# Sending only the routed tokens through the first mixture-of-experts layer of a four-layer cross-attention kernel

## The chip, the cores and the metric

The kernel runs on one core of a Trainium2 chip. The metric is the device time in microseconds (us) of one execution. One further execution was recorded by the hardware profiler; its rows are quoted below. TensorE is PE in them, its weight loads PEld, VectorE DVE, ScalarE ACT, GpSimd POOL, and the queue from which SyncE starts transfers SP or SPq.

## What is computed

Four layers, each an attention sublayer and a feed-forward sublayer, are applied to x of 1024 tokens (4 x 256) by 128 features in fp32. Each sublayer's output, times a tanh gate, is added to x. The change concerns the first layer's feed-forward sublayer: 9 experts, hidden width 352, of which every token uses two.

```python
logits = jnp.einsum('bsh,he->bse', x, Wr)
topk_w, topk_idx = jax.lax.top_k(softmax(logits), 2)
topk_w = topk_w / jnp.sum(topk_w, axis=-1, keepdims=True)
cw = zeros((T, E)).at[arange(T)[:, None], idxf].add(wf)
gate = jax.nn.silu(jnp.einsum('th,ehi->tei', xf, Wg))
hidden = gate * jnp.einsum('th,ehi->tei', xf, Wu)
out = jnp.einsum('tei,eih,te->th', hidden, Wd, cw)
```

## The kernel before

The eight sublayers are numbered 0 to 7 (0 is the first attention, 1 the first feed-forward sublayer, 3, 5 and 7 the later ones). The tokens are cut in two halves, u0 and u1, of 512 tokens (four tiles of 128), each with four PSUM banks of its own, so the two halves are independent but for the engines and queues that they share. Every sublayer is written as a generator whose `yield` ends a phase, once for each engine. The string ORDER (L58) is one list of the characters 0 and 1 (and t and f for the quantisation of weights on VectorE); `weave` walks it on every engine and runs the next phase of the half that is named. So each engine's queue, SP's and POOL's too, has a fixed order, and an instruction that waits holds up all that stands behind it, of both halves. Semaphores alone tie the engines together.

Sublayer 1 (`experts` with L = 1, L634, L986, L1340) computes all 9 experts for all 512 tokens of a half, in 27 steps: each step is one chunk of one expert (128, 128 and 96 of the 352 hidden columns), a gate matmul and an up matmul of 512 columns (L675, L678), a silu on ScalarE (L1003), a product on VectorE (L1375). After the three chunks of an expert come 12 down matmuls of 128 columns (L649), and VectorE adds the result times the combine weight `cw` to X, four instructions (L1352). The weight is zero for the seven experts that a token does not use. It has 31 phases; sublayer 0 has 38: norm, projections, 32 steps of two heads (indices 3 to 34 on TensorE, with three tail phases after them).

Sublayer 7 (`l3_ffn`) already dispatches its one expert a token: ranks by small matmuls with a triangular matrix (L854), places on VectorE (L1611 to L1625), four indirect DMAs on POOL that scatter the normalised rows to `xs_rows` in HBM (L479), SP loads back of `xs_rows` in blocks of 128 slots (L377), transposes (L870), 8 home blocks and 3 overflow blocks whose experts' weights SP fetches by a register (L385 to L387), SP stores to `ys_rows` (L404), and four indirect gathers on POOL (L487) before VectorE adds to X (L1668). The rsqrt of every normalisation is one POOL instruction (L461).

SP issues all loads at the start. Then, in this order and ahead of every phase of `weave`: the weights of sublayers 4 to 6 when the last weights of sublayer 3 are transposed (L347), and sublayer 7's weights into the place of sublayer 1's (`w_big`) when both halves are through sublayer 1 (L359, L360).

## Time and profile before

| | us |
|---|---|
| three runs, median (lowest to highest) | 638.09 (635.26 to 639.11) |
| the profiled execution | 635.17 |
| its span, first to last instruction | 633.5 |

The profiled execution ran 1.7 us longer than its span and 2.9 us shorter than the median. Its mean granted TensorE clock was 0.899 of full speed. A busy share of 82% for TensorE is a mean over stages that differ.

### The profile page before, as it was taken

Reading aid. Unit: us, or ns where it says so; the run is one execution under the profiler, and the core shown is the slowest. Engines: PE = TensorE matmul, PEld = TensorE weight load, DVE = VectorE, ACT = ScalarE, POOL = GpSimd, SP = SyncE. Lnnn points to the kernel's source line nnn. Section 1 sums busy time; section 2 is a strip of 40 time slices with the busy share of each in tenths; the row PEclk is TensorE's granted clock in tenths of the full one; section 3 lists DMA queues with packets and bytes.
Section 4 is the critical chain, followed back from the end, with each engine's and each line's share of the span. In section 5 each row is a group of like instructions: output and inputs, shape, how many; then the busy total and the mean of one; then the engine's idle time right before and its main releaser. Section 6 shows DMA issues by size and latency. Waiting matters only on the chain.

```text
span 633.5 us, 8969 instructions
## 1 busy us (share of the span) xinstructions
PE 519.1 (82%) x3055; PEld 410.7 (65%) x3055; DVE 400.3 (63%) x1253; ACT 241.5 (38%) x665; POOL 41.6 (7%) x62
## 2 busy tenths in 40 slices
PE   5599989995998999999998887785787553687791
PEld 4499979995665666767677766574565242657791
DVE  3687896778477665573666786698456888326211
ACT  2255543542222232435532525235243213455460
POOL 3000000001000000000000010000001011101222
PEclk9799997996899999999999997899687775789797
DMA  3882000000000000000306200000000000500432
GB/s 98 259 280 86 3 1 1 2 1 2 0 1 1 1 0 1 2 0 2 97 2 182 84 2 0 2 1 1 0 1 1 0 1 5 170 1 19 137 107 73
DMA packets 36500, 25.70 MB, mean 41 GB/s; under 512 B 2819, under 2 KB 33638, under 8 KB 36454
## 3 DMA queue, kind: packets, MB, share of 16 engines
q1 hardware_dynamic: 35942, 24.07, 12.9%
q0 software_dynamic: 512, 1.05, 0.5%
q8 instruction: 25, 0.41, 0.3%
q14 instruction: 21, 0.17, 0.1%
HBM read 21.18 MB, written 3.93 MB: 40 GB/s over the span
## 4 chain that ended last, share of the span: by engine, by line
PE 56%; DVE 23%; issue 6%; POOL 4%; DMA 4%; SPq 3%; ACT 2%; POOLq 0%; DVEq 0%
PE ps L498 50%; PE ps L586 3%; POOL rstd L461 3%; SPq L310 2%; DVE st L1166 2%; DVE xs L1145 2%; DVE XN L1150 1%; DVE X L1352 1%; DVE qm L1150 1%; DVE qm L1145 1%; DVE tmp L1145 1%; ACT big L941 1%; DMA rowv<-in_L_xattn_b 1%; PE ps L540 1%; POOL xs_rows L479 1%
## 5 line engine op out<-in xcount | busy, mean ns | idle before, releaser
L498 PE MATMUL ps<-XNT,w_big 128*128 128x512 f32 (+1 forms) x216 | 100.4, 604 | 1.9 <-DVE big L1145 1.9
L498 PE MATMUL ps<-FB,qm 128*128 128x128 f32 (+1 forms) x256 | 62.3, 370 | 6.6 <-DVE FD L1145 6.6
L498 PEld LDWEIGHTS ps<-XNT,w_big 128*128 128x128 f32 (+1 forms) x216 | 37.8, 184 | 41.1 <-issue 38.0
L1003 ACT ACTIVATE qm<-ps 128x512 f32<-128x512 f32 (+1 forms) x54 | 32.4, 602 | 75.6 <-PE ps L498 75.5
L1352 DVE SCALAR_TENSOR_TENSOR X<-ps,cw,X 128x128 f32<-128x128 f32 x144 | 40.3, 343 | 32.5 <-PE ps L498 32.4
L498 PEld LDWEIGHTS ps<-w_big,big 128*128 128x128 f32 (+1 forms) x432 | 54.9, 193 | 8.4 <-issue 8.2
L498 PE MATMUL ps<-w_big,big 128*128 128x128 f32 (+1 forms) x432 | 58.4, 277 | 0.1
L461 POOL TENSOR_TENSOR rstd<-veps,neg_half 128x4 f32<-128x4 f32 x22 | 22.2, 1011 | 533.2 <-DVE veps L1149 449.7
L978 ACT ACTIVATE big<-ps,nmx 128x128 f32<-128x128 f32 (+1 forms) x88 | 36.2, 416 | 46.1 <-DVE nmx L1149 45.4
L498 PEld LDWEIGHTS ps<-FC,big 128*128 128x128 f32 x384 | 52.4, 207 | 0.5 <-issue 0.5
L498 PE MATMUL ps<-FC,big 128*128 128x8 f32 x384 | 50.7, 253 | 0.0
L498 PE MATMUL ps<-w2t,big 128*128 128x128 f32 x312 | 43.2, 297 | 8.4 <-DVE X L1352 5.0
L1271 DVE TENSOR_REDUCE sc<-ps 128x2 f32<-128x256 f32 (+1 forms) x64 | 35.5, 554 | 22.1 <-PE ps L498 21.8
L498 PEld LDWEIGHTS ps<-w2t,big 128*128 128x128 f32 x312 | 41.5, 210 | 11.7 <-issue 6.0
L498 PEld LDWEIGHTS ps<-FB,qm 128*128 128x128 f32 x256 | 42.3, 208 | 9.7 <-issue 7.5
L1145 DVE TENSOR_TENSOR big<-ps,qm 128x512 f32<-128x512 f32 (+1 forms) x38 | 25.9, 687 | 21.1 <-PE ps L498 13.7
L1256 DVE COPY big<-ps 128x256 f32<-128x256 f32 (+1 forms) x64 | 35.6, 557 | 0.4 <-PE ps L586 0.4
L1008 ACT ACTIVATE big<-ps,w1s 128x512 f32<-128x512 f32 x36 | 23.7, 695 | 27.5 <-PE ps L498 27.5
L586 PE MATMUL ps<-ident,big 128*128 128x128 f32 x132 | 22.7, 282 | 8.9 <-DVE big L1256 8.9
L1150 DVE TENSOR_SCALAR XN<-X,mv,rstd 128x128 f32<-128x128 f32 x64 | 17.8, 341 | 18.0 <-POOL rstd L461 18.0
L978 ACT ACTIVATE tmp<-ps,nmx 128x128 f32<-128x128 f32 (+1 forms) x40 | 16.4, 416 | 32.6 <-DVE nmx L1149 32.4
L1145 DVE TENSOR_TENSOR qm<-ps,qm 128x512 f32<-128x512 f32 (+1 forms) x18 | 12.4, 686 | 25.7 <-PE ps L498 17.1
(301 smaller groups left out, 916.3 us busy)
## 6 DMA issues: line engine op xcount, KB each, us to landing
w_big<-in_L_ffn_W SPq DMA_DIRECT2D x16, 256.0 KB, 5.4
w12n<-in_L_ffn_W SPq DMA_DIRECT2D x9, 256.0 KB, 3.8
w_big<-in_L_ffn_Wg SPq DMA_DIRECT2D x9, 176.0 KB, 3.1
w_big<-in_L_ffn_Wu SPq DMA_DIRECT2D x9, 176.0 KB, 3.2
xs_rows<-big SPq DMA_DIRECT2D x2, 704.0 KB, 8.9
w_big<-in_L_ffn_Wd SPq DMA_DIRECT2D x9, 128.0 KB, 3.1
w12n<-in_L_ffn_expert_w SPq DMA_DIRECT2D x1, 1024.0 KB, 6.3
big<-xs_rows SPq DMA_DIRECT2D x4, 256.0 KB, 3.0
```

The source lines that it names most:

```text
L310: sp.dma_start(dst, src).then_inc(S(what), 16)
L461: nc.gpsimd.tensor_tensor(rstd[:, k, :], veps[:, k, :], neg_half[:, :], ALU.pow).then_inc(S("rstd"), 1)
L498: return nc.tensor.matmul(o, l, r, start=start, stop=stop)
L586: last = nc.tensor.transpose(bk(u, 2)[:, b, :], probs(u, s)[:, P * b:P * (b + 1)], ident[:, :])
L978: last = nc.scalar.activation(probs(u, s)[:, n * j:n * (j + 1)], bank(u, s % 2)[:, n * j:n * (j + 1)], ACT.Exp, bias=nmx[:, u, 2 * (s % 2) ...
L1003: nc.scalar.activation(qm[0:k, u, s % 2, :], bank(u, 2 * s % 3)[0:k, :], ACT.Silu).then_inc(S(f"g{u}"), 1)
L1008: nc.scalar.activation(hidden(u, s % (2 * nk)), bank(u, s % 3), ACT.Silu, scale=w1s[:, 0, 2 * n + j:2 * n + j + 1]).then_inc(S(f"h{u}"), 1)
L1145: return nc.vector.tensor_tensor(o, x, y, op)
L1150: return nc.vector.tensor_scalar(o, x, s1, s2, op0, op1)
L1256: nc.vector.tensor_copy(big[:, u, 2 + s % 2, 0:w], bank(u, 2)[:, 0:w]).then_inc(S(f"pt{u}"), 1)
L1271: step(nc.vector.tensor_reduce(m, bank(u, s % 2)[:, 0:2 * n].rearrange("p (j k) -> p j k", j=2), AX, ALU.max))
L1352: last = nc.vector.scalar_tensor_tensor(out=xt, in0=bk(u, 3)[:, t, :], scalar=cw[:, tok(t, u), n:n + 1], in1=xt, op0=ALU.mult, op1=ALU.add)
```

## The change

Sublayer 1 gets functions of its own (`l0_ffn` on every engine). The tokens' rows are scattered twice (once for each of the two experts) into `xs_rows`: 9 home blocks of 128 slots, one for each expert, and 7 overflow blocks whose owners are worked out on the chip. A block is three uniform chunks of 128 hidden columns, the third being columns 224 to 351 with zero rows in the down weights for the 32 columns that are computed twice: 3 gate, 3 up and 3 down matmuls of 128 columns. SP fetches the overflow blocks' weights into a ring of three places for each half, taken from buffers that are free there. ScalarE copies four blocks' outputs at a time out of bank 3; SP stores them to `ys_rows`; POOL gathers the rows twice; VectorE adds 2 x 4 tiles to X. Sublayer 1 has 27 phases in place of 31, and ORDER is a new string: u0 enters sublayer 1 at its position 67 (73 before), u1 at 90 (97). The two blocks of loads that stood ahead of `weave` on SP now stand in it: sublayer 7's weights behind u1's last store, those of sublayers 4 to 6 behind u0's turning of sublayer 3's weights. Helpers are shared with sublayer 7 (`ranks`, `order`, `places`, `owners`), and the constants are resized from 8 to 9.

```diff
-J3 = 3
-B3 = E3 + J3
+J0, J3 = 7, 3
+B0, B3 = E0 + J0, E3 + J3
+LAST0 = I0 - 2 * P
...
+    "pe": """ct_ps k0_ps v0_ps xT0_ps q0_ps qt_ps   xT1_ps lg1_ps rk1_ps   xT2_ps r_ps s2_ps mrow_ps mb_ps at2a_ps at2b_ps hc_ps hq_ps y2_ps
...
 ORDER = """
-01001100101010010110100100100101010011001t0101010110t01010101010010110101011tt0100100000tt0001000100
-10tt0t00000011001t00tt11011010101010101101t01t0101010100110101000100100f10010100010101f001010100100f
-1111110010010010110110101101101101100100101100110110010110110101110001111110110111010101101001010011
-110000101110100011011111111111111
+01010100110101001100100100101010010010010010010101001000t0101101011010101011t111t1010000001010110000
+00t0111110111t10t1tt0100t10t111tt1101010101t1t000010100101000100010010f00101001111010010010011101000
+11010f001001f010100110011010110111001000110101010101011010101110111101011010101101110010010110000011
+0100001011111111111111011
 """
 
...
+        ways = [[(FA[:, HC * u:HC * u + I0], FB[:, HC * u:HC * u + I0]) for u in range(2)],
+                [(xs[:, 0:I0], xm[:, 0:I0]), (w4f[:, 0:I0], w4f[:, I0:2 * I0])],
+                [(w6f[:, 0:I0], w6f[:, I0:2 * I0]), (w4f[:, 2 * I0:3 * I0], wm1f[:, 0:I0])]]
+        sparew = [[ways[i][u] + (buf[:, HC * u:HC * u + 3 * P].rearrange("p (k d) -> p k d", k=3),)
+                   for i, buf in enumerate((FC[:, :, :].rearrange("p t d -> p (t d)"), FD, tmp[:, :, :].rearrange("p a c -> p (a c)")))] for u in range(2)]
+        xs_rows = [nc.dram_tensor(f"xs_rows{u}", [B0 * P, P], F32).ap() for u in range(2)]
+        ys_rows = [nc.dram_tensor(f"ys_rows{u}", [B0 * P, P], F32).ap() for u in range(2)]
...
+        GROUPS0 = ((0, 4), (4, 8), (8, 12), (12, B0))
...
+        def lanes(u, b, i):
+            return bank(u, (2 * b + i) % 3)[:, 0:3 * P]
+        def gated(u, b):
+            return big2[:, u, HC * (b % 2):HC * (b % 2) + 3 * P]
...
+                load(w0d[P - LAST0:P, e, 2, :], a["L0_ffn_Wd"][e, 2 * P:I0, :], f"ld_e0_{e}")
...
-            if on(3):
-                sp.wait_ge(S("wt_ps"), prep[3][-1][0] + 1)
...
-            if on(1):
-                sp.wait_ge(S("down0"), E0)
-                sp.wait_ge(S("down1"), E0)
...
+            def over0(u, j):
+                wg, wu, wd = sparew[u][j % 3]
+                if j >= 3:
+                    sp.wait_ge(S(f"dn_{u}"), E0 + j - 2)
+                e = sp.value_load(ej[0:1, u, j:j + 1], min_val=0, max_val=E0 - 1)
+                sp.dma_start(wg, a["L0_ffn_Wg"][bass.ds(e, 1)].rearrange("o p i -> (o p) i")).then_inc(S(f"ow{u}_{j % 3}"), 16)
+                sp.dma_start(wu, a["L0_ffn_Wu"][bass.ds(e, 1)].rearrange("o p i -> (o p) i")).then_inc(S(f"ow{u}_{j % 3}"), 16)
+                down = a["L0_ffn_Wd"][bass.ds(e, 1)].rearrange("o i d -> (o i) d")
+                sp.dma_start(wd[:, 0:2, :], down[0:2 * P, :].rearrange("(k p) d -> p k d", p=P)).then_inc(S(f"ow{u}_{j % 3}"), 16)
+                sp.dma_start(wd[P - LAST0:P, 2, :], down[2 * P:I0, :]).then_inc(S(f"ow{u}_{j % 3}"), 16)
+            def store0(u, g):
+                b0, b1 = GROUPS0[g]
+                sp.wait_ge(S(f"y_{u}"), g + 1)
+                sp.dma_start(ys_rows[u].rearrange("(b p) d -> p b d", p=P)[:, b0:b1, :], tokens_in(u)[:, b0:b1, :]).then_inc(S(f"ys{u}"), 16)
+            def l0_ffn(L, u):
+                yield
+                yield
+                yield
+                sp.wait_ge(S(f"scattered{u}"), 2 * 16 * HT)
+                for g, (b0, b1) in enumerate(GROUPS0):
+                    sp.dma_start(tokens_in(u)[:, b0:b1, :], xs_rows[u].rearrange("(b p) d -> p b d", p=P)[:, b0:b1, :]).then_inc(S(f"xs{u}_{g}"), 16)
+                yield
+                need(sp, "ej1", u)
+                for j in range(3):
+                    over0(u, j)
+                yield
+                for _ in GROUPS0:
+                    yield
+                for b in range(B0):
+                    if b >= 5 and b % 4 == 1:
+                        store0(u, b // 4 - 1)
+                    if 3 <= b - 7 < J0:
+                        over0(u, b - 7)
+                    yield
+                store0(u, 3)
+                if u == 1:
+                    for v in range(2):
+                        sp.wait_ge(S(f"dn_{v}"), E0)
+                    for e in range(E3):
+                        load(w3a[:, e, :], a["L3_ffn_W1"][e], f"ld_e3_{e}")
+                        load(w3b[:, e, :, :], a["L3_ffn_W2"][e].rearrange("(k p) d -> p k d", p=P), f"ld_e3_{e}")
+                yield
+                yield
+            def l1_ffn(L, u):
+                for _ in prep_phases(L):
+                    yield
+                if u == 0:
+                    sp.wait_ge(S("wt_ps"), prep[3][-1][0] + 1)
+                    for i, n in enumerate("hcqkvo"):
...
@@ gpsimd @@
+            def l0_ffn(L, u):
+                rsqrt()
+                yield
+                yield
+                yield
+                need(pool, "pos1", u)
+                pool.wait_ge(S("zeroed"), 32)
+                for k in range(2):
+                    for t in range(HT):
+                        nc.gpsimd.indirect_dma_start(xs_rows[u], bass.IndirectOffsetOnAxis(ap=pos[:, u, HT * k + t:HT * k + t + 1], axis=0),
+                                                     XN[:, tok(t, u), :], None).then_inc(S(f"scattered{u}"), 16)
+                for _, _, wd in sparew[u]:
+                    nc.gpsimd.memset(wd[0:P - LAST0, 2, :], 0.0).then_inc(S(f"pad{u}"), 1)
+                yield
+                for _ in range(1 + len(GROUPS0) + B0):
+                    yield
+                yield
+                pool.wait_ge(S(f"ys{u}"), 64)
+                for k in range(2):
+                    for t in range(HT):
+                        nc.gpsimd.indirect_dma_start(picked(u, k)[:, t, :], None, ys_rows[u],
+                                                     bass.IndirectOffsetOnAxis(ap=pos[:, u, HT * k + t:HT * k + t + 1], axis=0)).then_inc(S(f"yg{u}"), 16)
+                yield
...
@@ tensor @@
+            def l0_ffn(L, u):
+                yield
+                turn_x(1, u)
+                yield
+                pe.wait_ge(S("ld_r"), 16)
+                yield from ranks(1, u, E0, w_r0[:, :])
+                for g, (b0, b1) in enumerate(GROUPS0):
+                    pe.wait_ge(S(f"xs{u}_{g}"), 16)
+                    if g == 3:
+                        need(pe, "ej1", u)
+                    for b in range(b0, b1):
+                        last = nc.tensor.transpose(bk(u, g)[:, b - b0, :], tokens_in(u)[:, b, :], ident[:, :])
+                    last.then_inc(S(f"tp{u}"), 1)
+                    yield
+                def up(b):
+                    pe.wait_ge(S(f"tx{u}"), {0: 2, 1: 3}.get(b, 4))
+                    if b < E0:
+                        pe.wait_ge(S(f"ld_e0_{b}"), 64)
+                    else:
+                        pe.wait_ge(S(f"ow{u}_{(b - E0) % 3}"), 64 * ((b - E0) // 3 + 1))
+                    wg, wu = (w0g[:, b, :], w0u[:, b, :]) if b < E0 else sparew[u][(b - E0) % 3][0:2]
+                    if b >= 2:
+                        pe.wait_ge(S(f"h_{u}"), b - 1)
+                    for i, (w, ready) in enumerate(((wg, "gt"), (wu, "up"))):
+                        if i and b:
+                            pe.wait_ge(S(f"g_{u}"), b)
+                        for j in range(3):
+                            f0 = min(P * j, I0 - P)
+                            last = mm(lanes(u, b, i)[:, P * j:P * (j + 1)], w[:, f0:f0 + P], tokens_t(u)[:, P * b:P * (b + 1)])
+                        last.then_inc(S(f"{ready}_{u}"), 1)
+                def down(b):
+                    if b == 0:
+                        pe.wait_ge(S(f"tx{u}"), 4)
+                    if b == E0:
+                        pe.wait_ge(S(f"pad{u}"), 3)
+                    if b >= 4 and b % 4 == 0:
+                        pe.wait_ge(S(f"y_{u}"), b // 4)
+                    pe.wait_ge(S(f"h_{u}"), b + 1)
+                    for j in range(3):
+                        w = w0d[:, b, j, :] if b < E0 else sparew[u][(b - E0) % 3][2][:, j, :]
+                        last = mm(bk(u, 3)[:, b % 4, :], gated(u, b)[:, P * j:P * (j + 1)], w, j == 0, j == 2)
+                    last.then_inc(S(f"dn_{u}"), 1)
+                for b in range(B0):
+                    up(b)
+                    if b:
+                        down(b - 1)
+                    yield
+                down(B0 - 1)
+                yield
+                yield
...
@@ scalar @@
+            def l0_ffn(L, u):
+                yield
+                take_x(1, u)
+                yield
+                need(act, "rd1", u)
+                made(nc.scalar.activation(sc[:, u, 8:12, 0:1], sc[:, u, 8:12, 0:1], ACT.Exp), "re1", u)
+                yield
+                yield
+                yield
+                for g, (b0, b1) in enumerate(GROUPS0):
+                    act.wait_ge(S(f"tp{u}"), g + 1)
+                    copy(tokens_t(u)[:, P * b0:P * b1], bank(u, g)).then_inc(S(f"tx{u}"), 1)
+                    yield
+                def take_out(g):
+                    act.wait_ge(S(f"dn_{u}"), 4 * g + 4)
+                    copy(tokens_in(u)[:, 4 * g:4 * g + 4, :], bk(u, 3)).then_inc(S(f"y_{u}"), 1)
+                for b in range(B0):
+                    act.wait_ge(S(f"gt_{u}"), b + 1)
+                    if b >= 2:
+                        act.wait_ge(S(f"dn_{u}"), b - 1)
+                    nc.scalar.activation(gated(u, b), lanes(u, b, 0), ACT.Silu).then_inc(S(f"g_{u}"), 1)
+                    if b >= 5 and b % 4 == 1:
+                        take_out(b // 4 - 1)
+                    yield
+                take_out(3)
+                yield
+                yield
...
@@ vector @@
+            def places(L, u, E, hots, fi):
+                need(dve, f"rk{L}_ps", u)
...
+                for k, hot in enumerate(hots):
+                    step(tt(own, slot, hot, ALU.mult))
+                    step(nc.vector.tensor_reduce(base[:, :, 0], own, AX, ALU.add))
+                    last = nc.vector.scalar_tensor_tensor(out=pos[:, u, HT * k:HT * (k + 1)], in0=fi[:, :, k], scalar=float(P), in1=base[:, :, 0],
+                                                          op0=ALU.mult, op1=ALU.add)
...
+            def l0_ffn(L, u):
+                made(norm_x(1, u), "xn1", u)
+                yield
+                yield
+                lgs, m8, fi = order(1, u, E0)
+                hots = scratch(u, 376, HT, E0), scratch(u, 412, HT, E0)
+                for k in range(2):
+                    last = tt(hots[k], *is_expert(E0, fi[:, :, k:k + 1], HT), ALU.is_equal)
+                step(last)
+                made(tt(ohb[:, u, 0:HT, 0:E0], hots[0], hots[1], ALU.add), "oh1", u)
+                d = sc[:, u, 8:12, 0:1]
+                made(tt(d, m8[:, :, 1:2], m8[:, :, 0:1], ALU.subtract), "rd1", u)
+                yield
+                at = places(1, u, E0, hots, fi)
+                yield
+                owners(1, u, E0, J0, at)
+                need(dve, "re1", u)
                 w = sc[:, u, 12:16, 8:12]
-                if L == 1:
-                    step(tt(oh_, it, fi[:, :, 1:2].to_broadcast([P, HT, E]), ALU.is_equal))
-                    step(ts(w[:, :, 0:1], d[:, :, 0:1], 1.0, None, ALU.add))
-                    step(nc.vector.reciprocal(w[:, :, 1:2], w[:, :, 0:1]))
-                    step(ts(w[:, :, 1:2], w[:, :, 1:2], gate, None, ALU.mult))
-                    step(tt(w[:, :, 2:3], w[:, :, 1:2], d[:, :, 0:1], ALU.mult))
-                    step(tt(oh_, oh_, w[:, :, 2:3].to_broadcast([P, HT, E]), ALU.mult))
-                    step(tt(ce, ce, w[:, :, 1:2].to_broadcast([P, HT, E]), ALU.mult))
-                    made(tt(ce, ce, oh_, ALU.add), f"cw{L}", u)
-                else:
-                    step(nc.vector.tensor_reduce(w[:, :, 0:1], d[:, :, 0:E], AX, ALU.add))
-                    step(nc.vector.reciprocal(w[:, :, 1:2], w[:, :, 0:1]))
-                    step(ts(w[:, :, 1:2], w[:, :, 1:2], gate, None, ALU.mult))
-                    step(ts(half(cw, u)[:, :, 0:1], w[:, :, 0:1], 0.0, gate, ALU.mult, ALU.add))
-                    made(tt(ce, ce, w[:, :, 1:2].to_broadcast([P, HT, E]), ALU.mult), f"cw{L}", u)
-            def experts(L, u):
-                E, ks, pair, s0, n0 = MOE[L]
-                nk = len(ks)
+                step(ts(w[:, :, 0:1], d, 1.0, None, ALU.add))
+                step(nc.vector.reciprocal(w[:, :, 1:2], w[:, :, 0:1]))
+                step(ts(half(cw, u)[:, :, 0:1], w[:, :, 1:2], tg[:, 4:5], None, ALU.mult))
+                made(tt(half(cw, u)[:, :, 1:2], half(cw, u)[:, :, 0:1], d, ALU.mult), "cw1", u)
+                yield
+                for _ in GROUPS0:
+                    yield
+                for b in range(B0):
+                    dve.wait_ge(S(f"g_{u}"), b + 1)
+                    dve.wait_ge(S(f"up_{u}"), b + 1)
+                    tt(gated(u, b), lanes(u, b, 1), gated(u, b), ALU.mult).then_inc(S(f"h_{u}"), 1)
+                    yield
+                yield
+                need(dve, "cw1", u)
+                for k in range(2):
+                    dve.wait_ge(S(f"yg{u}"), 2 * 16 * HT)
+                    for t in range(HT):
+                        xt = X[:, tok(t, u), :]
+                        last = nc.vector.scalar_tensor_tensor(out=xt, in0=picked(u, k)[:, t, :], scalar=cw[:, tok(t, u), k:k + 1], in1=xt, op0=ALU.mult, op1=ALU.add)
+                    if k == 0:
+                        step(last)
+                made(last, "x1", u)
+                yield
...
```

## Rows read from the trace of the kernel before

**Rows 1.** The page: busy time of the engines over the span.

```profile
PE 519.1 (82%) x3055; PEld 410.7 (65%) x3055; DVE 400.3 (63%) x1253; ACT 241.5 (38%) x665; POOL 41.6 (7%) x62
```

**Rows 2.** Windows by stage: busy time, instructions; then granted clock, DMA share, GB/s.

```profile
140.00:157.00 17.00, 10.30 (x53) 8.92 (x54) 13.25 (x49) 3.22 (x15) 2.01 (x2) 0.70 0.00 0
...
157.00:340.00 183.00, 180.89 (x930) 123.37 (x929) 112.82 (x357) 64.08 (x131) 4.03 (x4) 0.98 0.04 11
...
452.00:633.50 181.50, 119.89 (x696) 96.75 (x696) 89.62 (x308) 68.79 (x168) 23.70 (x24) 0.79 0.16 45
```

**Rows 3.** The chain of 255 to 345 us: start, duration, what.

```profile
306.99 33.69 PE ps L498 x208
```

**Rows 4.** Instructions on the tile w_big: duration min/median/max in ns, first and last start.

```profile
L498 PE MATMUL ps<-w_big,big x432: 272/275/421, 171.6 to 614.9; 128*128 128x128 f32 x116, 96*128 96x128 f32 x28
...
L498 PE MATMUL ps<-XNT,w_big x216: 590/592/1201, 160.3 to 332.4; 128*128 128x512 f32 x72, 128*96 128x512 f32 x36
...
L498 PE MATMUL ps<-w_big,qm x128: 273/275/275, 179.6 to 328.3; 128*128 128x128 f32 x64, 96*128 96x128 f32 x64
...
L498 PEld LDWEIGHTS ps<-qm,w_big x128: 190/192/337, 550.7 to 612.1; 128*128 128x128 f32 x128
```

**Rows 5.** Timeline of TensorE, 289 to 300 us: start, duration of the run, line.

```profile
291.12 2.84 PE L498 MATMUL ps<-w_big,big 128*128 128x128 f32 x24
...
293.80 1.48 PE L513 MATMUL ps<-ident,w12n 128*128 128x128 f32 x12
...
295.11 1.88 PE L498 MATMUL ps<-XNT,w_big 128*96 128x512 f32 x4
```

**Rows 6.** Timeline, u1's way into sublayer 7, 575 to 603 us.

```profile
575.64 0.86 DVE L1166 BATCH_NORM_STATS2 st<-X 128x6 f32<-128x128 f32 x4
...
578.89 0.95 PE L531 MATMUL ps<-ident,XN 128*128 128x128 f32 x4 [0.86 <-DVE XN L1150]
...
583.50 0.18 PE L498 MATMUL ps<-ohb,tri_b 128*128 128x8 bf16 x1 [1.81 <-DVE ohb L1145]
...
586.25 0.16 DVE L1625 SCALAR_TENSOR_TENSOR pos<-sc,FB 128x4 uint32<-128x4 f32 x1
...
590.58 0.96 POOL L479 DMA_INDIRECT xs_rows<-XN,pos  x1 [0.30 <-issue]
...
592.82 1.48 SPq L377 DMA_DIRECT2D big<-xs_rows  x3
...
595.65 2.91 PE L870 MATMUL ps<-ident,big 128*128 128x128 f32 x11 [3.16 <-DMA big<-xs_rows]
...
598.60 0.58 ACT L1113 ACTIVATE qm<-ps,colv 128x384 f32<-128x384 f32 x1 [0.26 <-PE ps L870]
```

**Rows 7.** Timeline, u1's way out of sublayer 7, 618 to 633.5 us.

```profile
620.27 0.56 DVE L1145 TENSOR_TENSOR big<-ps,w2t 128x384 f32<-128x384 f32 x1 [4.30 <-PE ps L498]
...
623.23 0.94 POOL L487 DMA_INDIRECT tmp<-ys_rows,pos  x1 [11.27 <-DMA ys_rows<-big]
...
626.97 0.95 POOL L487 DMA_INDIRECT tmp<-ys_rows,pos  x1 [0.30 <-issue]
...
629.56 1.14 DVE L1668 SCALAR_TENSOR_TENSOR X<-tmp,cw,X 128x128 f32<-128x128 f32 x4 [8.74 <-DMA tmp<-ys_rows,pos]
```

**Rows 8.** SP's issues, two fetches by a register, and a load's landing (page).

```profile
544.47 0.38 SPq L385 DMA_DIRECT2D w12n<-in_L_ffn_W  x1
...
546.66 0.34 SPq L385 DMA_DIRECT2D w12n<-in_L_ffn_W  x1
...
w_big<-in_L_ffn_Wg SPq DMA_DIRECT2D x9, 176.0 KB, 3.1
```

**Rows 9.** The chain of 40 to 56 us, two pieces a period of four attention steps apart.

```profile
43.03 1.87 PE ps L498 x13
...
50.08 1.87 PE ps L498 x13
```

**Rows 10.** Windows: u0's sublayer 4 from its norm to its last addition to X.

```profile
363.40:392.10 28.70, 23.00 (x118) 17.68 (x115) 21.49 (x79) 10.05 (x26) 2.01 (x2) 0.88 0.00 1
```

380 lines of the change are left out of this document (175 added, 205 removed).

## The prediction

> **What bounds the kernel now.** I read the page first. TensorE is busy 82% of the span [rows 1], but that is a mean, so I read the windows by stage next. From 157 to 340 us, where sublayer 1 of both halves lies with sublayer 2 and the start of 3, TensorE is busy 180.9 of 183 us at a clock of 0.98, while VectorE has 112.8 and ScalarE 64.1 [rows 2]. The chain says the same: 33.7 us of it at a stretch are matmuls [rows 3]. So in this stage time is TensorE's work. From 452 us on TensorE is busy 119.9 of 181.5 us at 0.79 [rows 2]: there the halves wait on each other's short steps. The change works in the first stage.
>
> **What it removes.** Sublayer 1's gate and up matmuls are the 216 instructions on XNT and w_big (two for each fp32 matmul: 2 halves x 27 steps x 2 x 2). Its down matmuls are 432: the 432 on w_big and big, less sublayer 7's 128, and the 128 on w_big and qm [rows 4]. The recorded duration of one is latency; what counts is the pace. Four of 512 columns take 1.88 us, the last of them 0.59, so one starts every 0.43; 24 of 128 columns take 2.84, the last 0.28, so one every 0.11 [rows 4, 5]. Removed: 216 x 0.43 = 92.9 and 432 x 0.11 = 47.5, together 140.4 us.
>
> **What it adds on TensorE.** 2 halves x 16 blocks x 9 matmuls x 2 = 576 instructions of 128 columns x 0.11 = 63.4 us; 32 transposes at 0.11 (12 take 1.48 us [rows 5]) = 3.5; 30 tiny rank matmuls, about 1.1 at a pace of 0.04 (from the start at 583.50 [rows 6] sublayer 7's 15 are over in about 0.55). Together 68.0. TensorE is 72.4 us lighter.
>
> Would small matmuls be held by their weights? A weight load of this shape is recorded with 0.19 us [rows 4], yet 128-column instructions, each with a load of its own, follow every 0.11 [rows 5], in proportion to the columns. The row decides for 0.11. The Trainium skill (TensorE: Matmul & The Clock Gate, section Back-to-back issue gap) states that in a real stream both operations set the spacing, about 81 ns at 128 columns where the columns alone give 56. By that ratio the 63.4 would be 92; the trace has no such excess.
>
> **What it adds beside TensorE.** Each half makes two trips through HBM; sublayer 7 shows their rows. Way in: from the norm's first instruction (575.64) to the places 10.6 us; the last of four scatters starts at 590.58, 4.3 later; 2.2 to SP's load, 2.8 to the first transpose [rows 6]. Eight scatters at POOL's pace of 1.25 [rows 7] add 5.0, so 10.6 + 4.3 + 5.0 + 2.2 + 2.8 = 25 us; the second rank list adds three steps on VectorE, some 0.6, which I leave in the rounding. Way out: a copy of the last blocks 0.6, then 2.4 to POOL, 3.7 for four gathers, 2.6 to VectorE [rows 7], 5.0 for four more, 2 x 1.14 for the additions: 16.6; the next norm up to its first transpose is 3.2 [rows 6], so 20 us. VectorE drops 54 products of 512 columns and 72 additions for 32 products of 384 (0.56 [rows 7]) and 16 additions, and is no bound. POOL gets 32 issues of some 0.96 [rows 6], 31 us, beside the 41.6 that it is busy now [rows 1].
>
> **What covers these trips** I read from the new ORDER.
> - u0's way in (positions 67 to 84) stands beside u1's last attention steps, indices 29 to 37 and what is left of 28. Four steps take 7.05 us, 1.76 each [rows 9]. Six steps (10.6), three light tail phases (2.5), the rest of step 28 and the own turn and logits of u0 (4) cover 17 of 25: **8 bare**. Bounds: 3, if VectorE falls behind on attention, and 15.
> - u1's logits and ranks (94, 95) are adjacent, with nothing between; VectorE's ordering lies bare, 1.8 [rows 6]: **2**. u1's scatters lie under seven blocks of u0 (96 to 103), 18 x 0.11 = 2.0 us each, 14 us and part of the next ones; I take nothing.
> - Ring: a fetch is 2.2 us between experts for three transfers [rows 8], 2.6 for four, and 3.1 to land: 5.7. For overflow blocks 3 to 6 it starts when the place's last user is down, with one block (2 us) between. u0's are interleaved with u1's blocks. u1's (133 to 142) meet u0's way out, 20 us, under which lie seven blocks of u1, 14 us: 6 bare. Both together **7**, bounds 4 and 18.
> - u1's way out has only u0's sublayer 2 and the turning of sublayer 3's weights beside it. The nearest row of such a chain is u0's sublayer 4: 28.7 us with TensorE 5.7 idle, although the other half worked beside it [rows 10]. I take 8 for sublayer 2 and 4 for the turning: **12**, bounds 6 and 22.
> - In step 5, 9 and 13 the down matmul waits for ScalarE's copy of bank 3, which is queued behind the silu of the block just begun: about 0.2 + 0.58 [rows 6] + 0.6, against 0.66 of up matmuls. Six times 0.8: **5**, bounds 0 and 8.
> - The clock: at 140 to 157 us, with TensorE busy 10.3 of 17, the granted clock is 0.70, so part of it was at the lower of the two levels [rows 2]. After three bare stretches I take 3.4 us at half the pace, 1.7 each: **5**, bounds 0 and 12.
>
> SP's moved blocks: u1's last store now has sixteen loads behind it (at rows 8's 0.4 us an issue some 7 us), and u0's later loads behind these; they are needed three sublayers on, so nothing.
>
> **The sum.** 633.5 - 72.4 + 8 + 2 + 7 + 12 + 5 + 5 = 600 us of span; plus 1.7 for the execution, 602; the median stood 2.9 above the profiled run, so 604.6. After sublayer 3 I count nothing either way: the halves run closer together, so less matmul work covers u0's sublayers 4 and 5, but u1's end comes sooner after u0's.
>
> **The rivals.**
> - Nearly all is kept. The cover holds at the lower bounds: 3 + 1 + 4 + 6 = 14: 633.5 - 72.4 + 14 + 4.6 = 580. For it: the 0.98 clock and the 1% idle before. Against: queues that are now tied to transfers.
> - Mostly given back: the upper bounds (15 + 2 + 18 + 22 + 8 + 12 = 77) would eat everything; two thirds of the way from 39 to them, 64, gives 630.
> - **Slower: the trips lie bare.** Place: the in-order queues of TensorE and POOL in both halves. If every phase of the other half stands behind the waiting one, the trips cost 2 x (14.3 + 16.6), the way in counted from the places, so 62, with 5.7 for two ring fetches a half, 23 more: 85 against 72.4, or 651 with the usual 4.6 on top. It decides from the point where more than 72 us are uncovered. Against it: 62 us of the other half's blocks and attention stand between by ORDER.
> - **Paced by the weights.** Were each 128-column instruction as long as its 0.19 us load, the 576 would take 109 in place of 63: 46 back, 650. The rows of the same shape speak against it [rows 4, 5]. The rule of the Trainium skill cited above is of this kind.
> - No effect, the end being set elsewhere: sublayer 1 would have to be off the chain, and rows 2 and 3 exclude that for both halves.
>
> **Chances.** The forecast (585 to 618) 0.50; nearly all kept (below 585) 0.14; mostly given back (618 to 631.7) 0.19; within 1% 0.08; slower 0.09, of which 0.08 the trips and 0.01 the weights. One per cent, 6.4 us, is about what a measurement of this kernel can tell from no change. So faster 0.83. The range 580 to 636 leaves out about 0.07 below and 0.13 above.
>
> **What would show it.** The removed group of 512-column instructions gone; 576 of 128 columns at 0.11 us, TensorE's total near 447 plus clock losses; the first transposes of u0 some 25 us after its norm, with 8 us idle before them; POOL's 16 issues a half at 1.25; u1's last up matmuls near 250 us, where they were at 332.4 [rows 4]; idle TensorE under 12 us between u1's last down matmul and u0's third sublayer. I am wrong if the trips' waits sum to over 50 us, if a fetch through the ring takes far more than 5.7, or if the stretch after sublayer 3, which I left alone, grows or shrinks by over 15.

## The result

The changed kernel takes 606.42 us (median, 604.85 to 610.55) where the kernel before took 638.35 beside it: ratio 0.9529, interval 0.9497 to 0.956, so 4.7% faster. Its profiled execution has a span of 603.1 us at a mean granted clock of 0.852; before it was 633.5 at 0.899. The sum had said 600 of span and 604.6 of median.

The page of the changed kernel, busy time of the engines and the line of the granted clock in 40 slices; the first answers [rows 1]:

```profile
PE 470.0 (78%) x3045; PEld 406.8 (67%) x3045; DVE 373.2 (62%) x1207; ACT 230.7 (38%) x656; POOL 74.9 (12%) x101
...
PEclk9799999976667999986969999798796785698796
```

TensorE's recorded work fell from 519.1 to 470.0, by 49.1 us, and its idle time rose from 114.4 to 133.1, by 18.7: together the 30.4 us of span. The sum had made the same 30 or so of other parts, 72.4 less work and 41 given back. The lower of the clock's two levels is half of the upper, so twice (1 - mean clock) times the span is the time spent there: 2 x 0.101 x 633.5 = 128 us before, 2 x 0.148 x 603.1 = 179 after. Half of these 51 us is 25, about the 23 us by which the fall in recorded work is short of 72.4.

Windows of the changed kernel, the stretches of [rows 2] and three more: length, busy time (instructions) of TensorE, its weight loads, VectorE, ScalarE, GpSimd, then granted clock, DMA share, GB/s.

```profile
140.00:157.00 17.00, 16.11 (x98) 14.00 (x98) 12.84 (x62) 4.78 (x20) 1.25 (x2) 0.70 0.00 1
157.00:340.00 183.00, 155.10 (x1066) 142.16 (x1067) 103.45 (x357) 64.74 (x154) 38.06 (x44) 0.86 0.36 108
452.00:603.00 151.00, 102.21 (x620) 84.30 (x620) 72.71 (x264) 57.82 (x143) 22.56 (x23) 0.75 0.19 54
157.00:186.00 29.00, 25.75 (x145) 24.23 (x146) 18.95 (x69) 9.99 (x27) 10.25 (x13) 0.69 0.38 111
...
209.00:262.00 53.00, 44.38 (x359) 42.30 (x358) 27.46 (x83) 13.90 (x28) 8.81 (x9) 0.95 0.55 160
262.00:307.00 45.00, 33.20 (x196) 29.30 (x196) 24.20 (x73) 16.43 (x63) 9.73 (x10) 0.80 0.46 141
```

The stretch 157 to 340 is the finding in one row. Before, TensorE was busy 180.9 of 183 us at 0.98 [rows 2]. Now it is busy 155.1 at 0.86: it is no longer the bound, and what it does goes slower. VectorE with 103.5 of 183 isn't the bound as a share either. What is left, as the wait list below suggests, are chains of short steps from engine to engine.

How the halves moved, by the end of the last addition to X (timeline of VectorE):

| end of | before | after | gained |
|---|---|---|---|
| u0's sublayer 1 | 252.1 | 257.2 | -5.1 |
| u1's sublayer 1 | 339.1 | 288.9 | 50.2 |
| u0's sublayer 3 | 362.6 | 351.5 | 11.1 |
| u1's sublayer 3 | 448.1 | 412.8 | 35.4 |
| u1's sublayer 6 | 575.1 | 544.0 | 31.1 |
| u0's sublayer 7 | 614.8 | 586.6 | 28.2 |
| u1's sublayer 7 | 630.7 | 600.4 | 30.3 |

u1 leaves sublayer 1 earlier by 50 us, and 20 of these are gone by the end. But u0 leaves it 5 us later: the new order lets u1 catch up at u0's cost. The mean gain of the two halves is 23 us at the end of sublayer 1, 23 at the end of sublayer 3 and 29 at the end of sublayer 7. So between sublayers 1 and 3 the halves trade (u1 loses 15, u0 gains 16), and in the mean nothing is lost behind sublayer 1: what is missing of the 72.4 us is missing by then.

The pace of the small matmuls is as the rows of before had it. Timeline of TensorE at full clock, where u0's last blocks alternate with u1's: start, duration of the run, shapes, number.

```profile
237.14 0.83 PE L591 MATMUL ps<-w_big,big 128*128 128x128 f32 x6
237.81 0.83 PE L591 MATMUL ps<-FC,big 128*128 128x128 f32 x6
238.48 1.50 PE L591 MATMUL ps<-qm,w_big 128*128 128x128 f32 x12
239.82 0.83 PE L591 MATMUL ps<-w_big,big 128*128 128x128 f32 x6
```

From 237.14 to 239.82 stand 24 instructions of 128 columns, 0.112 us each, although each has a weight load of its own ([rows 5]: 24 in a run of 2.84).

u0's way in, timeline of TensorE and of GpSimd (in brackets the idle time before, and what ended it):

```profile
169.16 2.87 PE L591 MATMUL ps<-FC,big 128*128 128x8 f32 x12
171.88 3.51 PE L755 MATMUL ps<-ident,big 128*128 128x128 f32 x16
```

```profile
156.75 1.18 POOL L549 DMA_INDIRECT xs_rows<-XN,pos  x1 [13.14 <-DVE pos L1497]
158.24 0.96 POOL L549 DMA_INDIRECT xs_rows<-XN,pos  x1 [0.30 <-issue]
...
165.87 0.95 POOL L549 DMA_INDIRECT xs_rows<-XN,pos  x1 [0.30 <-issue]
```

Eight scatters start every 1.27 to 1.5 us, over 9.1. The first transposes come 31 us after the norm (at 141.05 in VectorE's timeline), not 25. Most of the excess lies ahead of the first scatter, which starts 15.7 us after the norm where 10.6 was read from sublayer 7. Yet no idle time stands right before the transposes: u1's attention filled it, at a clock of 0.50 (from 157 to 175). The 16 transposes take 3.51 us, 0.22 each where twelve took 1.48 at full clock [rows 5].

What TensorE waited for from 167 to 310 us (line waited at, what ended the wait: us in all, times, longest):

```profile
PE ps L591 <- issue: 3.9, 2, 3.2
PE ps L624 <- DVE XN L1303: 3.5, 3, 1.8
PE ps L591 <- ACT big L1045: 2.2, 6, 0.4
PE ps L591 <- DVE sc L1638: 2.2, 1, 2.2
PE ps L591 <- DVE ohb L1298: 2.2, 1, 2.2
...
PE ps L755 <- DMA big<-xs_rows: 1.6, 3, 0.9
```

Only 1.6 us are waits for the blocks coming back from memory. The 3.9 stand ahead of blocks whose weights come through the ring (the profile names no releaser for them), the 2.2 at ohb are u1's ranks, the 2.2 at ACT big the six copies behind the silu. So the question is not which trip lies bare, but why 72 us less work on the engine that set the pace gave 30.

### The profile page after: what moved, and what is told of

It is laid out like the page before. It is cut to its first block, busy times and chain, and to the rows that moved or that the text cites. A ratio compares the mean times of both kernels' runs of the same rounds, so it can differ in the third digit from the quotient of the medians.

```text
span 603.1 us, 9084 instructions
## 1 busy us (share of the span) xinstructions
PE 470.0 (78%) x3045; PEld 406.8 (67%) x3045; DVE 373.2 (62%) x1207; ACT 230.7 (38%) x656; POOL 74.9 (12%) x101
## 4 chain that ended last, share of the span: by engine, by line
PE 42%; DVE 28%; issue 10%; POOL 7%; DMA 6%; SPq 3%; ACT 3%; POOLq 0%; DVEq 0%
PE ps L591 35%; PE ps L679 4%; POOL rstd L530 3%; SPq L332 2%; DVE xs L1298 2%; DVE X L1565 2%; DVE st L1319 2%; DVE XN L1303 2%; PE ps L633 1%; DMA big<-xs_rows 1%; DMA ys_rows<-big 1%; DMA rowv<-in_L_xattn_b 1%; DMA xs_rows<-XN,pos 1%; POOL qm L560 1%; POOL xs_rows L549 1%
## 5 line engine op out<-in xcount | busy, mean ns | idle before, releaser
L591 PE MATMUL ps<-FB,qm 128*128 128x256 f32 (+1 forms) x256 | 64.8, 381 | 7.7 <-DVE FD L1298 7.7
L591 PE MATMUL ps<-FC,big 128*128 128x8 f32 (+1 forms) x420 | 57.9, 260 | 0.9 <-ACT big L1045 0.8
L591 PE MATMUL ps<-qm,w_big 128*128 128x128 f32 x344 | 48.2, 293 | 0.5 <-ACT big L1140 0.5
L591 PEld LDWEIGHTS ps<-qm,w_big 128*128 128x128 f32 x344 | 45.3, 209 | 1.1 <-ACT big L1140 0.7
L1298 DVE TENSOR_TENSOR big<-ps,big 128x384 f32<-128x384 f32 x32 | 17.7, 555 | 33.2 <-PE ps L591 33.1
L591 PE MATMUL ps<-w_big,big 128*128 128x128 f32 x236 | 34.0, 286 | 2.8 <-ACT big L1045 1.5
L1140 ACT ACTIVATE big<-ps 128x384 f32<-128x384 f32 x32 | 15.6, 491 | 50.7 <-PE ps L591 50.5
L591 PEld LDWEIGHTS ps<-w_big,big 128*128 128x128 f32 x236 | 30.5, 200 | 3.8 <-ACT big L1045 2.2
L679 PEld LDWEIGHTS ps<-ident,big 128*128 128x128 f32 x132 | 17.3, 156 | 16.1 <-issue 14.1
L1565 DVE SCALAR_TENSOR_TENSOR X<-ps,cw,X 128x128 f32<-128x128 f32 x72 | 20.2, 342 | 12.0 <-PE ps L591 11.9
```

Source lines behind the costliest of these rows:

```text
L591: return nc.tensor.matmul(o, l, r, start=start, stop=stop)
L679: last = nc.tensor.transpose(bk(u, 2)[:, b, :], probs(u, s)[:, P * b:P * (b + 1)], ident[:, :])
L1140: nc.scalar.activation(gated(u, b), lanes(u, b, 0), ACT.Silu).then_inc(S(f"g_{u}"), 1)
L1298: return nc.vector.tensor_tensor(o, x, y, op)
L1565: last = nc.vector.scalar_tensor_tensor(out=xt, in0=bk(u, 3)[:, t, :], scalar=cw[:, tok(t, u), n:n + 1], in1=xt, op0=ALU.mult, op1=ALU.add)
```

## The experiments

Theory 1: TensorE's work fell as computed, and part of it went back through the granted clock; the trips are covered. Theory 2: trips and ring waits lying bare gave the gain back. All ratios are to the kernel before on the same chip, whose median was 635.6 to 637.0 us. The first four kernels below shared a chip. Differences of later ones to the changed kernel's 606.4 compare medians from different chips and can be off by some 1 us or more; the ratios say by how much.

**The changed kernel again**, as the measure for the others.

> The changed kernel itself, beside the others on one chip. Both theories: 603 to 610 us, ratio to the kernel before 0.950 to 0.956; it is the number that the next kernels are compared with.

606.36 us, 0.95 (0.9445 to 0.9555). Its profiled execution was one of the longer, 608.7 us. Windows 125 to 155 of the first profile and of this one, a stretch that begins ahead of anything that the change reaches but the order:

```profile
125.00:155.00 30.00, 22.83 (x155) 20.86 (x154) 22.39 (x86) 7.32 (x30) 2.01 (x2) 0.78 0.00 1
```

```profile
125.00:155.00 30.00, 25.57 (x139) 23.40 (x138) 20.33 (x76) 6.29 (x26) 2.01 (x2) 0.58 0.00 1
```

The same program, 0.78 and 0.58, and 155 against 139 instructions done. So the clock of a stretch differs from one execution to the next, and u0's scatters start 2.4 us later in the second (159.2 against 156.75). Single traces are compared below with that in mind.

**Without the trips.**

```diff
-  indirect_dma_start(xs_rows[u], ... XN ...)      # 8 scatters a half
-  dma_start(tokens_in(u)[:, b0:b1, :], xs_rows[u] ...)
-  transpose(bk(u, g)[:, b - b0, :], tokens_in(u)[:, b, :], ident)
+  transpose(bk(u, g)[:, b - b0, :], XN[:, tok(b % 4, u), :], ident)
-  store0(u, g); indirect_dma_start(picked(u, k) ... ys_rows[u])
-  wait yg; in0=picked(u, k)[:, t, :]
+  wait y_ >= 4; in0=tokens_in(u)[:, 4 * k + t, :]
```

> Leaves out the trips through memory in the first layer's FFN sublayer: no scatter, no loads of blocks, no stores, no gathers. The transposes read four norm tiles over and over, and VectorE adds the first eight result blocks, so every matmul, copy and silu stays and the order of the streams is the same. Theory 1 (TensorE's work fell, part of it went back through the granted clock, the trips are mostly covered): only the idle time that the trips leave on TensorE goes, some 2 us before each half's transposes and gate blocks, some 8 of the 11.8 us of idle in 262:307; 10 to 15 us less than the changed kernel, 591 to 597 us, and the half-clock stretch around 166 to 186 stays. Theory 2 (the trips lying bare is what gave back the gain): 27 us or more less, 578 us or below.

599.97 us, 0.9422 (0.938 to 0.9465): 6.4 us less than the changed kernel. The four trips (two halves, in and out) are worth 6.4 us in all. Theory 2 asked for 27. Theory 1's 10 to 15 was too much too. Theory 1 had also expected that 8 of the 11.8 us of idle time from 262 to 307 would go. They stay; TensorE is idle 12.4 us of that window here:

```profile
262.00:307.00 45.00, 32.62 (x196) 27.31 (x194) 25.57 (x90) 17.42 (x66) 2.01 (x2) 0.85 0.42 129
```

**The same, with u0's blocks earlier in the written-out order** (positions 74 to 91):

```diff
-11t111t10100000010
+11t0000010101t0111
```

> As e2_no_trips, and in the written-out order the first half's eight block phases (transposes, first blocks) stand some eight positions earlier, among the second half's last attention steps, where the kernel before had its 512-column expert matmuls. TensorE had no idle time there to give back. Theory 1: dense work among the attention steps keeps the clock up from about 158, the half-clock stretch 166 to 186 shrinks to under 10 us, and the time falls by a further 6 to 10 us against e2_no_trips, 582 to 590 us. Theory 2: order alone changes nothing where nothing was idle, within 2 us of e2_no_trips.

603.98 us, 0.9481 (0.9437 to 0.9524): 4.0 more than without the move, where 6 to 10 less was expected. The clock did answer, 157 to 175 us had 0.58 without the move and 0.81 with it. What the wait list of 175 to 310 shows instead:

```profile
PE ps L609 <- DVE XN L1288: 11.8, 2, 10.8
```

u0's blocks were done sooner, u1's attention was not: its norm came when VectorE was through, and TensorE had nothing left to do for 10.8 us. Work moved ahead fills one hole and opens the next.

**Added work for the clock.**

```diff
 for s in range(STEPS + 3):
+    if u == 1 and s >= 26:
+        mm(bank(0, s % 2), ident[:, :], CT[:, 0:HC])
```

> The changed kernel with one idle-purpose matmul of 512 fp32 columns (identity against CT, into a bank of the first half that nobody reads then) ahead of each of the second half's last nine attention steps, steps 26 to 34: 9 x 0.86 = 7.7 us of added TensorE work at full clock, 15 us at half. Theory 1: the added columns hold the clock up between 141 and 186, so that the half-clock time there falls from about 31 us by 10 or more, and the time stays within 4 us of the changed kernel although TensorE does more. If the clock there doesn't answer to the added work: 8 to 15 us more than the changed kernel, 614 to 621 us, half-clock time as before. Theory 2 says nothing of the clock and has the time up by the added work, less what hides in 6 us of idle: 2 to 9 us more.

605.05 us, 0.9521 (0.9464 to 0.9578), the changed kernel's time. Windows 157 to 175, first the changed kernel, then this one:

```profile
157.00:175.00 18.00, 17.18 (x77) 16.45 (x78) 11.90 (x42) 5.13 (x19) 8.19 (x11) 0.50 0.38 112
```

```profile
157.00:175.00 18.00, 15.89 (x91) 11.87 (x90) 13.14 (x51) 5.29 (x19) 9.40 (x12) 0.88 0.40 119
```

The clock rises from 0.50 to 0.88, TensorE does more instructions in less busy time; over the whole run it is busy 467.0 us against 470.0 and 476.6 in the two profiles of the changed kernel, with 7.7 us of work added. Both halves of Theory 1's expectation hold. The added work costs what the clock gives, no more. Why the higher clock gained nothing stands in the timeline of TensorE:

```profile
171.25 4.12 PE L758 MATMUL ps<-ident,big 128*128 128x128 f32 x16 [1.85 <-DMA big<-xs_rows]
```

u0's transposes come 31 us after its norm (140.43) here too, and now TensorE waits 1.85 us for the scattered blocks. The trip sets the time there. At the lower level attention work covered it; at the higher one a wait shows.

**One list instead of two** (the second expert's rows are neither scattered nor gathered).

```diff
-for k in range(2):      # scatters and gathers
+for k in range(1):
```

> Leaves out the second list of each half in the first layer: four indirect DMAs each way instead of eight, so the rows of the second expert are not moved (the matmuls stay). GpSimd is done some 5.1 us earlier on each side. Theory 1 (trips covered, all of them together worth the 6.4 us that leaving them out gave): 2 to 4 us less than the changed kernel, 602 to 605 us. Theory 2 (each trip bare): 4 x 5.1 = 20 us less, 586 us.

599.98 us, 0.9416 (0.9386 to 0.9446): 6.4 less, above the 2 to 4 expected, far from 20, and as much as leaving out all trips. So the second list accounts for what the trips cost. Whether it is GpSimd's issue time or the second half of the rows moved, no run separates.

**Without the ring's refills.**

```diff
 if j >= 3:
-    sp.wait_ge(S(f"dn_{u}"), E0 + j - 2)
+    return
```

> Leaves out the four later refills of each half's three overflow buffers, so overflow blocks 3 to 6 reuse the weights there: no wait for a buffer, 32 DMAs and 5.3 MB less. Theory 1: only the waits seen at the ring's boundary go (3.2 us with 0.6 us beside it), 603 to 606 us. Rival (the refills' traffic slows the other transfers, and the blocks wait for weights): 8 us or more less, below 598.

603.24 us, 0.9485 (0.9453 to 0.9518). By the medians 3.1 less (by the ratios 1); the intervals overlap with the changed kernel's, so it isn't shown as a gain, and a cost of 8 us or more is excluded. The ring's wait of 3.2 us is gone, but a wait of the same size for VectorE stands in its place:

```profile
251.09 2.31 DVE L1549 SCALAR_TENSOR_TENSOR X<-qm,cw,X 128x128 f32<-128x128 f32 x8 [4.05 <-DMA qm<-ys_rows,pos]
254.01 0.91 PE L591 MATMUL ps<-FC,big 128*128 128x128 f32 x6 [3.62 <-DVE big L1298]
```

VectorE waits 4 us for u0's gathers, and u1's product stands behind u0's additions in its fixed order. So u0's way out does hold up u1's blocks, through VectorE's queue, and in the changed kernel the ring's wait lies over the same time (additions at 254.89).

**Three small edits together:**

```diff
+    take_out(b // 4 - 1)   # now ahead of the silu
     nc.scalar.activation(gated(u, b), lanes(u, b, 0), ACT.Silu)
-    take_out(b // 4 - 1)
-...1010110000   (order: u1's rank phases adjacent)
+...1010101000   (a block phase of u0 between them)
-then_inc(S(f"yg{u}"), 16)
+then_inc(S(f"{'yg' if k else 'yf'}{u}"), 16)
```

> Three small edits of the changed kernel that keep its result: the copy out of bank 3 stands ahead of the silu of its block on ScalarE (predicted 5 us, seen as 2.2 us of waits), the second half's two rank phases have a block phase of the first half between them (2.2 us of wait), and the two lists of gathers count on semaphores of their own, so that VectorE adds the first list while the second lands (1.1 us a half). If idle time on TensorE counts one for one: 5 to 6 us less than the changed kernel, 600 to 601 us. If idle time and clock answer for each other there (what waits less runs at no other pace, since another chain sets it): 0 to 2 us less, 604 to 606 us.

604.11 us, 0.95 (0.9456 to 0.9544): 2.3 less by the medians, none by the ratios, inside the noise. Of the waits taken away one came back. From 185 to 215 us, first the changed kernel (the second profile, taken beside the first kernels), then this one:

```profile
PE ps L755 <- DMA big<-xs_rows: 3.3, 3, 2.2
PE ps L591 <- DVE ohb L1298: 2.2, 1, 2.2
```

```profile
PE ps L755 <- DMA big<-xs_rows: 4.9, 1, 4.9
```

Without the 2.2 us at the ranks TensorE only reached its wait for the scattered blocks sooner.

**Gate and up twice:**

```diff
-last = mm(lanes(u, b, i)[...], w[:, f0:f0 + P], tokens_t(u)[...])
+for _ in range(2):
+    last = mm(lanes(u, b, i)[...], w[:, f0:f0 + P], tokens_t(u)[...])
```

> The changed kernel with each of its 192 gate and up matmuls of 128 columns issued twice, same result: 192 x 0.11 = 21 us more TensorE work at full clock (10.6 us a half). It measures what a microsecond of TensorE work is worth there, the first term of the sum, which was taken one for one. One for one: 18 to 24 us more, 624 to 630 us. If part of added work fills idle time and holds the clock (as the filler did at no cost): 6 to 14 us more, 612 to 620 us, and the half-clock time falls.

631.99 us, 0.9938 (0.9909 to 0.9968): 25.6 more. The expectation miscounted: 192 matmuls are 384 instructions (the page has 3429 against 3045), so the work added is 384 x 0.11 = 42.2 us, not 21. Against that, 25.6 is a rate of 0.61.

**One chunk of three:**

```diff
-for j in range(3):      # gate and up
+for j in range(1):
```

> The changed kernel with one of three gate and up chunks issued, the other two left out: 128 matmuls, 256 instructions by 0.11 us, 28 us less TensorE work at full clock, the other side of the doubled ones. If each microsecond of TensorE work is worth the same on both sides (0.6): 17 us less than the changed kernel, 589 us. If TensorE stops being the bound there and the trips, GpSimd's issues and VectorE set the pace: 0 to 8 us less, 598 to 606 us.

602.29 us, 0.9455 (0.9396 to 0.9514): 4.1 less for 256 x 0.11 = 28.2 us of work (2789 instructions), a rate of 0.15; by the intervals not over some 0.36. The mean clock fell to 0.823, the lowest of all: 2 x 0.177 x 601.3 = 213 us at the lower level.

**The kernel before with half the columns:**

```diff
-mm(bank(u, 2 * s % 3)[0:k, :], w0g[...], XNT[:, cols(u)])
+mm(bank(u, 2 * s % 3)[0:k, 0:256], w0g[...], XNT[:, HC * u:HC * u + 256])
     # up alike
-for t in range(HT):
+for t in range(2 if L == 1 else HT):      # down
```

> The kernel before, with half of the dense matmuls' columns left out in the first layer's FFN: gate and up go over 256 of 512 tokens, down over two of four tiles. TensorE has 92.9/2 + 47.5/2 = 70.2 us less at full clock, about what the change takes away net (72.4), but with no dispatch, no trip, no ring and the old order; ScalarE and VectorE keep their work. If the gain was returned by what the change adds beside the matmuls: 60 to 70 us less than before, 566 to 576 us. If less TensorE work is by itself worth only some 0.6 of its time there, since idle time and a lower clock take its place once TensorE is not saturated (as the doubled gate and up matmuls showed, 42 us of work for 25.6): 35 to 45 us less, 591 to 601 us, half-clock time well above the 130 us of before.

608.01 us, 0.954 (0.9489 to 0.9591): 27.9 less than the kernel before for 70.2 us of work taken away, a rate of 0.40, and neither 60 to 70 nor quite 35. This kernel has no scatter, no gather, no ring, and the old order, and it lands on the changed kernel's time, though not by the same way: u1 leaves sublayer 1 26.8 us earlier than before (50.2 in the changed kernel) and u0 18.6 earlier (5.1 later there), in the mean 23 us in both, and the 26 of the end are reached there. Windows 157 to 340 of it, of the doubled one and of the one-chunk one, to be read against 180.9 at 0.98 before and 155.1 at 0.86 after:

```profile
157.00:340.00 183.00, 154.35 (x864) 129.08 (x864) 131.75 (x431) 75.62 (x159) 5.80 (x6) 0.88 0.11 32
```

```profile
157.00:340.00 183.00, 165.07 (x1270) 156.71 (x1270) 88.39 (x309) 51.51 (x136) 37.56 (x43) 0.90 0.36 108
```

```profile
157.00:340.00 183.00, 144.02 (x823) 128.66 (x824) 104.53 (x372) 64.48 (x156) 38.10 (x44) 0.75 0.36 108
```

The less TensorE has to do, the less of the stretch it is busy and the lower its clock (the halved kernel's 0.88 beside 0.86 being the one step the other way). So much of a gain is returned without any of what the change adds. But the halved kernel keeps the products, silus and additions of all 27 steps: VectorE is busy 131.75 of the 183 us, against 103.45 in the changed kernel, and TensorE waits 10.2 us for its products. Its 0.40 is the rate of a kernel with that load, and may be too low for the change.

**Fillers in waits only**, with the copy and the gather edits of the small ones, on the changed kernel's order:

```diff
+def warm(n, o):
+    for _ in range(n):
+        mm(o, ident[:, :], CT[:, 0:HC])
+if u == 1 and s == 24: warm(5, bank(0, 0))   # attention
+warm((3, 5)[u], bank(u, 3))                  # ahead of xq
+warm((1, 8)[u], bank(u, 2))                  # ahead of ab
+warm((1, 3)[u], bank(u, 1))                  # ahead of hn
```

> The changed kernel with the separate gather counts and the copy ahead of the silu (of e7_small, not its order), and with added matmuls of 512 fp32 columns whose results nobody reads, placed only where TensorE was seen waiting 3 to 12 us for VectorE: five in the second half's attention (the wait of 6.5 us at 133), three and five ahead of sublayer 5's transposes, one and eight ahead of sublayer 6's, one and three ahead of its later ones. 26 x 0.86 = 22 us of work at full clock put into waits. Theory 1a (a low clock costs time by itself): the half-clock time falls by 30 us or more and the time by 6 to 15 us, 591 to 600 us. Theory 1b (the low clock stands where another engine sets the pace, and TensorE at half clock merely takes up time that it would wait): half-clock time falls alike, the time stays within 3 us of e7_small, 601 to 607 us.

596.13 us, 0.9373 (0.9336 to 0.9409): 10.2 less than the changed kernel, and the fastest of all here. The three-edit kernel accounts for at most 2.3 of that. Its page's busy row, and then how the first filler lies in the 6.5 us wait (timeline of TensorE; two instructions a matmul):

```profile
PE 476.4 (80%) x3097; PEld 402.2 (68%) x3097; DVE 372.8 (63%) x1207; ACT 230.5 (39%) x656; POOL 74.9 (13%) x101
```

```profile
133.33 4.46 PE L592 MATMUL ps<-CT,ident 128*128 128x512 f32 x10
139.98 0.41 PE L684 MATMUL ps<-ident,big 128*128 128x128 f32 x2 [2.19 <-DVE big L1419]
```

In the changed kernel the two transposes behind that wait started at 140.01 and took 0.66 us; here 139.98 and 0.41. The mean clock is 0.901, which is 2 x 0.099 x 592.4 = 117 us at the lower level in place of 179. This profile is the fastest of the four executions; by the medians of all (0.891, and 0.8535 for the changed kernel's eight) it is 130 in place of 177. By the ratios the gain is 8 to 10 us, after which of the two measurements of the changed kernel is taken. The window 480 to 520, the changed kernel, then this one (22 of its 110 instructions are fillers, and it is some 10 us ahead, so not the same work lies in it):

```profile
480.00:520.00 40.00, 22.20 (x110) 17.34 (x110) 25.18 (x98) 10.80 (x22) 4.60 (x5) 0.66 0.01 2
```

```profile
480.00:520.00 40.00, 27.04 (x110) 16.97 (x109) 26.52 (x109) 9.03 (x18) 6.98 (x7) 0.83 0.09 26
```

A stretch that is free of this shift, from the end of u1's sublayer 3 to the end of its sublayer 6, takes 127.7 us here and 129.9 to 131.4 in the profiles of the three-edit and the changed kernel. Theory 1a holds: a low clock costs time by itself. That it does so because TensorE's short operations are links of the chain is how I read it. The price is small: 47 us less at the lower level for 8 to 10 us, some 0.2 us each (an estimate from these medians, with the two small edits in it). The Trainium skill (TensorE: Matmul & The Clock Gate, section Part 1: The HAM clock gate) counts the cost of the ramp as under 1% of a typical kernel's span. That is said of the way up from the lower level; here the clock fell again and again, and filling a few waits, with the two edits, gave 1.3 to 1.7%.

**The kernel before with fillers in its own waits:**

```diff
+if u == 1 and s == 30: warm(5, bank(0, 0))   # attention
+warm((3, 1)[u], bank(u, 3))                  # ahead of xq
+warm((8, 0)[u], bank(u, 2))                  # ahead of oh7
```

> The kernel before with added matmuls of 512 fp32 columns, results unread, in its own waits of TensorE for VectorE: five in the 6.5 us at 143 (the wait that e11_fill_gaps fills at 133), three and one ahead of sublayer 5's transposes, eight in the first half's 10.4 us ahead of sublayer 7's ranks. If a low clock costs the kernel before as much as the changed one, it gains as much as that did, 8 to 10 us, 626 to 629 us. If the clock is a cost that the change raised (before its TensorE is saturated at full clock from 174 to 359 and has less to win), 2 to 5 us, 631 to 634 us. If the fillers only cost: 636 us or more.

633.49 us, 0.9954 (0.993 to 0.9978): 2.1 less. The kernel before had less to win: the mean clock (median of all executions) goes from 0.899 to 0.909, some 13 us less at the lower level. That is again some 0.2 us for each. There are 17 matmuls in four places against 26 in seven, so the two aren't quite the same treatment; that it gains, and less, is shown.

## Why the prediction was right, step by step

**The total was right, its parts were not.** The forecast of 604.6 (580 to 636) stands 1.8 under the 606.4 measured, for a sum in which two large terms were off in opposite directions.

- **Work removed and added, 72.4: right as a count, mis-sized as time.** 576 instructions at 0.112 us, the 512-column group gone. What was wrong is the step from work to time, one for one. For the kernel before, 70.2 us of work taken away gave 27.9 (with VectorE's load kept). Around the changed kernel the next 42.2 are worth 0.61, the next 28.2 less only 0.15. The prediction took the rate of the saturated stretch [rows 2] for all 72. At 0.40 the term would have been some 29 us, with nothing left for the terms behind it to take.
- **u0's way in, 8 bare: 0 idle.** The trip was longer than said (31 us from the norm, 25 predicted), but attention at the lower level stretched under it. What was called bare time showed up as slow time: with the clock raised by the filler, 1.85 us of it lay bare and the end stayed where it was.
- **u1's adjacent ranks, 2: 2.2 measured**, and worth nothing: taken away, the wait moves to the blocks (4.9 us).
- **Ring and u0's way out, 7:** 3.9 us of waits at the ring, 1 to 3 by the run without refills, where u0's way out held up u1's blocks for 3.6 in the ring's place, through VectorE's queue. The prediction had the ring and blocks of u1 against that trip, but not VectorE's order. u0's way out took 22.2 us from the last copy (238.68) to the next transposes (260.89), where 20 was worked out, and u1's blocks lay over it.
- **u1's way out beside u0's sublayer 2, 12:** TensorE is idle 45.0 - 33.2 = 11.8 us from 262 to 307. The size is right, the cause isn't shown: without any trip TensorE is idle 12.4 us in that window. What lies bare are the short steps of u0's sublayer 2 and the turning of the weights, and taking the way out away does not fill them.
- **The copy behind the silu, 5:** six waits, 2.2 us. Oversized by half.
- **The clock, 5:** 51 us more at the lower level, some 25 us more of recorded TensorE time: five times the term. As time of the whole kernel it is less. At the 0.2 us that both filler kernels show for each microsecond at the lower level, the 51 cost 8 to 11, about twice the term (an estimate; the fillers put work into waits and are not the reverse of the change). The rows that should have warned are 0.70 in 140 to 157 with TensorE 40% idle, and 0.79 from 452 on, both in [rows 2]: where TensorE isn't saturated in this kernel its clock can be that low (0.88 in [rows 10]). The three bare stretches by 1.7 were the wrong form of that term. The Trainium skill (the same page, section HAM oscillation — how this bites in real kernels) makes the penalty half of the time spent at the low level. By that the 51 us give 25, and the recorded work agrees with its 23; the time gained by the fillers does not, at 0.2 instead of 0.5.

Why the two errors cancelled: in part because idle time and slow time are one account. In the stretch that the filler was put into, a clock of 0.88 in place of 0.50 brought a wait and no time. The predicted 34 us of idle and 5 of clock came as 19 and 23: 72.4 - 18.7 - 23.3 = 30.4. That line is bookkeeping of the two traces and gives no causes. That the forecast came within 1.8 us, for terms that were wrong one by one, is luck in the main: what the runs price is 6.4 for the trips, 1 to 3 for the ring, 0 to 2.3 for the small waits and an estimated 8 to 11 for the clock, some 15 to 23 of the 42 us that were given back.

**The rivals.** Nearly all kept (580) fell with the 606.4 measured, though its picture of the trips was the better one: they cost 6.4 us, the ring 1 to 3. Mostly given back and the trips bare (630, 651) fell with the time too, and the kernel without trips says that the trips are not where it went. Paced by the weights fell with 24 instructions in 2.68 us. The stretch after sublayer 3, left alone in the sum, costs u1 5 of its 35 us, inside the 15 that were named, while u0 gains there.

**What stays open.** What took the other 19 to 27 us of the 42; by the marks of the halves it went ahead of the end of sublayer 1. And why the kernel without any of the added trips, ring or GpSimd work ends level with the one that has them. VectorE's work fell by 27 us with the change (400.3 to 373.2), in the halved kernel not at all (398.4), and the order was written anew; either may pay for the trips and the ring. No run separates them. Nor was a kernel tried with the trips gone and a fresh order for it.

## To carry to other kernels

When an engine is 98% busy in a stage, a cut of its work by a third is not worth its own size: price the first part at one for one only until the next chain sets the pace, and ask by an experiment with half the work left out of the old kernel roughly what a version without overhead could bring, before building it; the other engines keep their full load in such a kernel, so its answer errs low. Where matmul work gets sparse, read the granted clock of stretches that are sparse already, but don't take every microsecond of slow work for one of time: here it cost some 0.2. A few useless matmuls into a free bank, placed where TensorE is seen waiting, can be worth more (8 to 10 us of 606 here, with two small edits) than taking the waits away one by one.
